# A second routing's exponential as a power of e on GpSimd, and silu's table loaded ahead of the convolution

## The chip, the cores and the metric

The kernel runs on all 8 cores of one Trainium2 chip, one launch, no exchange between cores. The metric is the device time in microseconds of the slowest core. Engines are named as in the profile: PE is TensorE (PEld its weight loads), DVE is VectorE, ACT is ScalarE, POOL is GpSimd, SP is SyncE, which issues the DMAs.

## The reference

The input x is 4 x 512 x 128, the context 4 x 32 x 128, all in fp32. Four layers follow each other, each with a residual and a layer norm of its input:

```
x = x + attention(norm(x), ctx)          # 16 heads, 32 keys
x = x + ffn0(norm(x))                    # 8 experts 128x128, softmax router, top 2 renormalised
x = x + memory(ctx, norm(x))             # old half of the context through a strided convolution, rest shifted
x = x + ffn1(norm(x))                    # 8 experts, silu(x w1) * (x w3), then w2; H = 176
```

The last layer is the one that the change is about:

```
scores = softmax(xf @ w_router.T)                   # 8 experts
expert_weights, expert_indices = top_k(scores, 2)   # not renormalised
h = silu(einsum('td,edh->eth', xf, w1)) * einsum('td,edh->eth', xf, w3)
y = einsum('eth,ehd->etd', h, w2)
out = sum of expert_weights * selected y
```

## The kernel before, in words

Each core owns 256 rows of x, as two tiles of 128 rows, TAIL and HEAD, which are worked on in that order (`ORDER`). Every engine has its instructions written out by hand, in one block for each engine, and runs them in program order; semaphores alone connect the engines. The order of the work is therefore the order of the lines in each block.

The stages are: norm and attention; second norm, routing `route(0)` and eight experts; third norm and the memory layer, where HEAD gets four convolution matmuls (L874) on `convZ` (copied from PSUM by ACT, L418) and both tiles get a shift matmul; fourth norm, routing `route(1)` and the gated expert layer.

The gated layer works on hidden units of all experts in eleven chunks of 128. PE runs `first(c)` (L900) for c = 0 to 10. A chunk is two products, with w1 and w3, each in three passes over high and low parts (L704, L705, L708), 128x128 by 128x256. After chunk 0 PE computes the router's logits (`route_logits`, L893), after chunk 4 (`GATE_AT`) it runs `spread_gates()` (L913), which waits for `gate_ready[1]` and transposes gate_wide (L917). Chunks from the seventh on reuse PSUM banks and wait for `gated_ready`, the DVE product of an earlier pair. Then `second(c)` (L920) runs the second layer, for the eleven chunks in the order `SECOND`: the first six in three passes, with a wait for `hidden_lo`, the other five as plain fp32 (L923).

ACT runs `silu(c)` (L425, activation L427) for each chunk, and in between `split(n)` (L429, activation L431), the high part of a hidden pair. DVE runs `route(1)` (L484), then `gate_in(n)` (L673, silu times the w3 product, `gated`) and `weigh(n)` (L678, times the gate, `hidden`). POOL runs `deviation(k)` (L302, operation L306), which computes 1/sqrt(variance) as a power of -0.5, `low_part` (L308, operation L310) for weights, and the low parts of the hidden pairs (L353).

`route(1)` on DVE: scaled logits (L496), the eight largest (L499), `below` = logits minus the largest (L502), which signals `below_ready[1]`; a copy and two match_replace (L505, L509); then a wait for `ex_ready[1]`, the sum `total` (L513), `picked` (L515), the reciprocal `inv` (L518) and gate_wide (L529), which signals `gate_ready[1]`. The exponential between `below` and `ex` is `exponentials(1)` on ACT (L366, activation L368), on 128 partitions with 2 tiles of 8 + 2 columns, 128x20.

On ACT the order before the layer is: `high_part` of w2 (L359), the wait for the convolution's transposed block and the copy to convZ (L418), `x_high(1)` (L364), the copy to xc1T (L422), `exponentials(1)`, then the silus. Exp and silu lie in different tables of ACT; the loads of tables (ACT_TABLE_LOAD) are put in by the compiler ahead of the activation that needs another table.

On POOL the queue behind `low_part` of the second piece of w3 is: wait for `gate_ready[1]`, `low_part` of w2, the three low parts of hidden pairs. At its head stand memsets, first minus_half (L313), then those that build the identity (L314, L315), which DVE and PE use.

```
                pool.tensor_tensor(rstd[:, k, at], mean_var[:, k, at, 1], minus_half[:, at], ALU.pow)
```

Of the kernel before, what the change touches and what calls it, by code (L numbers as in the profile page):

```python
# [14 lines left out]
def block_program(nc, x_rows, qk_pack, bias_rows, vo_pack, ffn0_pack, be, conv_pack, ctx_rows, w13_pack, w2_pack, out):  # L15
    f32 = mybir.dt.float32
    f32r = mybir.dt.float32r
    ALU = mybir.AluOpType
    ACT = mybir.ActivationFunctionType
# [6 lines left out]
    P = 128  # L26
    D = 128
    TILES = x_rows.shape[1] // D
# [8 lines left out]
    E = be.shape[0]  # L37
# [11 lines left out]
    TOP = 2  # L49
# [28 lines left out]
    with es:  # L78
        def sb(name, shape, dt=f32):
            return es.enter_context(nc.sbuf_tensor(name, shape, dt))  # L80

        def sem(name):
            return es.enter_context(nc.semaphore(name))

        def flat(v):
            names = " ".join("abcd"[:len(v.shape) - 1])
            return v.rearrange(f"p {names} -> p ({names})")
# [13 lines left out]

        idle_operand = sb("idle_operand", [P, S], f32r)
        minus_half = sb("minus_half", [P, TILES])
        scratch = sb("scratch", [P, 2])


# [55 lines left out]
        below = [sb(f"below{k}", [P, TILES, E + TOP]) for k in range(2)]  # L162
        ex = [sb(f"ex{k}", [P, TILES, E + TOP]) for k in range(2)]
# [72 lines left out]
        below_ready = [sem(f"below_ready{k}") for k in range(2)]  # L236
        ex_ready = [sem(f"ex_ready{k}") for k in range(2)]
# [31 lines left out]
        @block.sync  # L269
        def _(sp):  # L270
            sp.dma_start(flat(x[:, :, :]), x_rows).then_inc(ld_x, 16)
            sp.dma_start(qk_in[:, :], qk_pack).then_inc(ld_qk, 16)

            sp.wait_ge(ld_x, 16)
            sp.dma_start(vo_in[:, :], vo_pack).then_inc(ld_vo, 16)
            sp.wait_ge(rows_zeroed, 1)
            sp.dma_start(rows[0:1, :], bias_rows).then_inc(ld_rows, 16)
            sp.dma_start(ffn0_in[:, :], ffn0_pack).then_inc(ld_ffn0, 16)
            sp.dma_start(w13_in[:, 0, :], w13_pack[:, 0:EH]).then_inc(ld_w1, 16)
            sp.dma_start(w13_in[:, 1, :], w13_pack[:, EH:2 * EH]).then_inc(ld_w3, 16)  # L280
            sp.dma_start(w2_in[:, :], w2_pack).then_inc(ld_w2, 16)
            sp.dma_start(flat(conv_w[:, :, :]), conv_pack).then_inc(ld_conv, 16)

            sp.wait_ge(pads_zeroed, 2)
            sp.dma_start(be_pad[0:E, :], be).then_inc(ld_be, 16)
            sp.dma_start(ctx_pad[0:CTX, :], ctx_rows).then_inc(ld_ctx, 16)

            sp.wait_ge(yT_ready, 1)
            sp.dma_start(out, yT[:, :]).then_inc(stored, 16)
            sp.wait_ge(stored, 16)  # L290

        @block.gpsimd
        def _(pool):
            own = [0]

            def link(ins):

                own[0] += 1
                ins.then_inc(pool_step, 1)
                pool.wait_ge(pool_step, own[0])  # L300

            def deviation(k):  # L302

                for n, at in enumerate([slice(t, t + 1) for t in ORDER] if k in BY_TILE else [slice(0, TILES)]):
                    pool.wait_ge(var_ready[k], n + 1 if k in BY_TILE else TILES)
                    pool.tensor_tensor(rstd[:, k, at], mean_var[:, k, at, 1], minus_half[:, at], ALU.pow).then_inc(rstd_ready[k], 1)  # L306

            def low_part(part, whole, at, high_ready, low_ready, n=1):  # L308
                pool.wait_ge(high_ready, n)
                pool.tensor_tensor(part[lo][:, at], whole[:, at], part[hi][:, at].bitcast(f32), ALU.subtract  # L310
                                   ).then_inc(low_ready, 1)

            pool.memset(minus_half[:, :], -0.5)  # L313
            link(pool.memset(diagonals[:, :], 0.0))  # L314
            pool.affine_select(out=diagonals[:, :], in_=diagonals[:, :], compare_op=ALU.not_equal, fill=1.0, base=P - CTX,  # L315
                               pattern=[[-1, 2 * P]], channel_multiplier=1).then_inc(ident_ready, 1)
            pool.memset(ones[:, :], 1.0).then_inc(ones_ready, 1)
            pool.memset(be_pad[:, :], 0.0).then_inc(pads_zeroed, 1)
            pool.memset(ctx_pad[:, :], 0.0).then_inc(pads_zeroed, 1)
            deviation(0)  # L320

            pool.wait_ge(xn_ready[0], TILES)
            pool.wait_ge(masks_ready, 1)
            pool.wait_ge(KT_lo, 1)
            pool.tensor_tensor(K_all[lo][:, :, :], KT_p[lo][:, :].bitcast(f32).unsqueeze(1).broadcast_to([P, H, NKEY]),
                               head_mask[:, :].unsqueeze(2).broadcast_to([P, H, NKEY]), ALU.mult).then_inc(K_all_lo, 1)
            pool.wait_ge(ld_x, 16)
            pool.wait_ge(ld_vo, 16)
            pool.tensor_tensor(x_bo[:, :, :], x[:, :, :], bo_rows.unsqueeze(1).broadcast_to([P, TILES, D]), ALU.add
                               ).then_inc(x_bo_ready, 1)  # L330
            link(pool.memset(place_conv[:, :], 0.0))
            pool.memset(place_conv[0:1, P - COMP:P], 1.0).then_inc(places_ready, 1)
            pool.memset(convZ[:, :, :], 0.0).then_inc(convZ_zeroed, 1)
            for n, at in enumerate(PIECES0):
                low_part(ffn0_p, ffn0_in, at, ffn0_hi, ffn0_lo, n + 1)

            pool.wait_ge(ld_w1, 16)
            pool.tensor_copy(w1_p[hi][:, PIECES[0]], w13_in[:, 0, PIECES[0]]).then_inc(w1_first_hi, 1)
            deviation(1)
            low_part(w1_p, w13_in[:, 0, :], PIECES[0], w1_first_hi, w1_lo)  # L340
            pool.wait_ge(weight_ready, 1)
            low_part(w1_p, w13_in[:, 0, :], PIECES[1], w1_hi, w1_lo)
            low_part(w3_p, w13_in[:, 1, :], PIECES[0], w3_hi, w3_lo, 1)
            deviation(2)
            deviation(3)

            pool.wait_ge(xn_ready[NORM[1]], TILES)
            low_part(w3_p, w13_in[:, 1, :], PIECES[1], w3_hi, w3_lo, 2)
            pool.wait_ge(gate_ready[1], 1)
            low_part(w2_p, w2_in, PIECES[0], w2_hi, w2_lo)  # L350
            for n in range(len(SPLIT)):
                pool.wait_ge(hidden_hi, n + 1)
                pool.tensor_tensor(hidden_p[lo][:, PAIRS[n], :], hidden[:, PAIRS[n], :],  # L353
                                   hidden_p[hi][:, PAIRS[n], :].bitcast(f32), ALU.subtract).then_inc(hidden_lo, 1)

        @block.scalar
        def _(act):
            def high_part(part, whole, at, ready):
                act.activation(part[hi][:, at], whole[:, at], ACT.Copy).then_inc(ready, 1)  # L359
# [3 lines left out]
                    act.wait_ge(xT_psum[k], turn(t))  # L363
                    act.activation(xT_p[k][hi][:, cols(t)], ps_xT[t][:, 0:P], ACT.Copy).then_inc(xT_hi[k], 1)  # L364

            def exponentials(k):  # L366
                act.wait_ge(below_ready[k], 1)
                act.activation(flat(ex[k][:, :, :]), flat(below[k][:, :, :]), ACT.Exp).then_inc(ex_ready[k], 1)  # L368


            act.wait_ge(seed_ready, 1)
# [25 lines left out]
            x_high(0)  # L397
            act.wait_ge(ld_w3, 16)
            high_part(w3_p, w13_in[:, 1, :], PIECES[0], w3_hi)
            exponentials(0)  # L400
            high_part(w3_p, w13_in[:, 1, :], PIECES[1], w3_hi)

            act.wait_ge(weight_ready, 1)
# [9 lines left out]
                        act.activation(gate0T[0:E, :], ps_gate0T[0:E, 0:S], ACT.Copy).then_inc(gateT_ready, 1)  # L413
            act.wait_ge(ld_w2, 16)
            high_part(w2_p, w2_in, PIECES[0], w2_hi)
            act.wait_ge(convZ_psum, 1)
            act.wait_ge(convZ_zeroed, 1)
            act.activation(convZ[:, :, P - COMP:P], ps_convZ[:, 0:CTX].rearrange("p (c j) -> p j c", j=CONV), ACT.Copy  # L418
# [1 line left out]
            x_high(1)  # L420
            act.wait_ge(xcT_psum, TILES)
            act.activation(xc1T[:, :], ps_xcT[:, 0:S], ACT.Copy).then_inc(xcT_ready, 1)  # L422
            exponentials(1)

            def silu(c):  # L425
                act.wait_ge(h_psum, c + 1)
# [577 lines left out]
```

## Time and the profile before

| what | us |
|---|---|
| median of 2 runs | 46.53 (46.51 to 46.55) |
| profiled execution, its own time | 45.84 |
| its span, slowest core (core 0) | 44.1 |
| spans of the 8 cores | 43.3 to 44.1 |
| PE busy | 38.5 (87% of the span) |
| DVE busy | 28.7 (65%) |
| POOL busy | 23.5 (53%) |
| ACT busy | 19.6 (44%) |

The span goes from the first to the last instruction on a core; the time of an execution has more around it. Busy times overlap. A matmul's duration includes its way through the pipeline, so successive matmuls start closer together than they last.

### The profile page before, as it was taken

The numbers are of one execution on the slowest core, as the hardware profiler recorded it, in microseconds if no ns is written. First come the engines' busy times: TensorE is split into PE (matmuls) and PEld (weight loads), VectorE is DVE, ScalarE is ACT, GpSimd is POOL, SyncE is SP. The second block draws the span as 40 slices with busy tenths as digits, with TensorE's granted clock in tenths as the row PEclk, the third lists the DMA queues.
The fourth block names the chain that finished last, engine by engine and source line by source line (L and its number), as shares of the span: only waits on it lengthen the run. The fifth ranks groups of instructions, "written<-read, shape, count | busy, mean of one in ns | idle before, by whom it ended". The sixth has DMA issues, their size and how long they took to land.

```text
span 44.1 us, 796 instructions; the slowest of 8 cores (43.3 to 44.1 us)
## 1 busy us (share of the span) xinstructions
PE 38.5 (87%) x257; PEld 33.6 (76%) x257; DVE 28.7 (65%) x114; ACT 19.6 (44%) x52; POOL 23.5 (53%) x33
## 2 busy tenths in 40 slices
PE   0999893989999999999999999699999999999600
PEld 0998662667987958878998985599999999899200
DVE  2857793596054878999686698529469999980000
ACT  3940280025804638379961002506994898200200
POOL 4707209928993079529994346920492299920000
PEclk9999999999999999999999999999999999999999
DMA  0279289998999952000000000000000000000012
GB/s 0 56 212 30 74 330 341 235 225 210 307 307 317 286 228 62 0 7 0 0 0 0 0 0 0 0 7 0 0 0 0 15 0 0 0 0 0 0 37 82
DMA packets 1350, 3.71 MB, mean 84 GB/s; under 512 B 169, under 2 KB 578, under 8 KB 1346
## 3 DMA queue, kind: packets, MB, share of 16 engines
q1 hardware_dynamic: 1346, 3.66, 30.4%
q8 instruction: 2, 0.03, 0.3%
q14 instruction: 2, 0.02, 0.1%
HBM read 3.53 MB, written 0.13 MB: 83 GB/s over the span
## 4 chain that ended last, share of the span: by engine, by line
PE 70%; DMA 15%; DVE 5%; ACT 2%; issue 1%
DMA vo_in<-vo_pack 10%; PE banks L704 8%; PE banks L708 8%; PE banks L705 7%; PE bank L923 5%; DMA x<-x_rows 5%; PE banks L850 4%; PE banks L773 4%; PE bank L704 4%; PE bank L708 3%; PE bank L705 3%; PE banks L874 2%; PE banks L813 2%; PE banks L821 2%; DVE negmax L577 2%; PE bank L885 2%
## 5 line engine op out<-in xcount | busy, mean ns | idle before, releaser
L310 POOL TENSOR_TENSOR w_lo<-w_in,w_hi 128x768 fp32r<-128x768 f32 (+1 forms) x5 | 8.6, 1725 | 4.3 <-DVE gate_wide L529 2.5
L306 POOL TENSOR_TENSOR rstd<-mean_var,minus_half 128x1 f32<-128x1 f32 (+1 forms) x7 | 4.0, 572 | 5.5 <-DVE mean_var L461 5.5
L704 PE MATMUL banks<-x1T_hi,w_hi 128*128 128x256 f32 x22 | 6.4, 292 | 0.4 <-ACT x1T_hi L364 0.4
L708 PE MATMUL banks<-x1T_lo,w_hi 128*128 128x256 f32 x22 | 6.2, 283 | 0.0
L705 PE MATMUL banks<-x1T_hi,w_lo 128*128 128x256 f32 x22 | 6.1, 280 | 0.0
L714 PE MATMUL banks<-idle_operand 128*128 128x256 f32 x17 | 4.2, 411 | 1.2 <-DVE idle_operand L534 1.2
L353 POOL TENSOR_TENSOR hidden_lo<-hidden,hidden_hi 128x512 fp32r<-128x512 f32 x3 | 3.8, 1289 | 1.7 <-ACT hidden_hi L431 1.7
L704 PEld LDWEIGHTS banks<-x1T_hi,w_hi 128*128 128x128 f32 x22 | 4.1, 188 | 0.6 <-ACT x1T_hi L364 0.6
L714 PEld LDWEIGHTS banks<-idle_operand 128*128 128x128 f32 x17 | 3.6, 307 | 1.2 <-DVE idle_operand L534 1.2
L675 DVE TENSOR_TENSOR gated<-banks,silu_h 128x512 f32<-128x512 f32 (+1 forms) x6 | 3.8, 640 | 1.1 <-ACT silu_h L427 1.0
L705 PEld LDWEIGHTS banks<-x1T_hi,w_lo 128*128 128x128 f32 x22 | 4.2, 190 | 0.0
L708 PEld LDWEIGHTS banks<-x1T_lo,w_hi 128*128 128x128 f32 x22 | 4.1, 188 | 0.0
L682 DVE TENSOR_TENSOR hidden<-bank,gated 128x512 f32<-128x512 f32 (+1 forms) x6 | 3.8, 640 | 0.1
L427 ACT ACTIVATE silu_h<-banks 128x256 f32<-128x256 f32 x11 | 3.5, 383 | 0.3 <-PE banks L708 0.3
L310 POOL TENSOR_TENSOR ffn_lo<-ffn_in,ffn_hi 128x512 fp32r<-128x512 f32 (+1 forms) x2 | 2.7, 1354 | 1.1 <-DVE ffn_hi L586 1.1
L359 ACT ACTIVATE w_hi<-w_in 128x640 fp32r<-128x640 f32 (+1 forms) x4 | 3.1, 778 | 0.0
L923 PE MATMUL bank<-hidden,w_in 128*128 128x256 f32 x10 | 2.5, 379 | 0.0
L850 PE MATMUL banks<-weighted,diagonals 128*128 128x128 f32 x16 | 2.3, 275 | 0.0
L431 ACT ACTIVATE hidden_hi<-hidden 128x512 fp32r<-128x512 f32 x3 | 1.9, 632 | 0.6 <-DVE hidden L682 0.6
L850 PEld LDWEIGHTS banks<-weighted,diagonals 128*128 128x128 f32 x16 | 2.1, 191 | 0.1
L456 DVE BATCH_NORM_STATS2 bn<-banks 128x6 f32<-128x128 f32 x4 | 1.2, 299 | 1.4 <-PE banks L796 0.7
L438 ACT ACTIVATE yT<-bank 128x256 f32<-128x256 f32 x1 | 0.4, 383 | 3.8 <-PE bank L923 3.8
(184 smaller groups left out, 100.2 us busy)
## 6 DMA issues: line engine op xcount, KB each, us to landing
w_in<-w_pack SPq DMA_DIRECT2D x3, 704.0 KB, 10.4
ffn_in<-ffn_pack SPq DMA_DIRECT2D x1, 520.0 KB, 5.2
vo_in<-vo_pack SPq DMA_DIRECT2D x1, 256.0 KB, 4.5
conv_w<-conv_pack SPq DMA_DIRECT2D x1, 256.0 KB, 11.5
qk_in<-qk_pack SPq DMA_DIRECT2D x1, 160.0 KB, 2.3
x<-x_rows SPq DMA_DIRECT2D x1, 128.0 KB, 2.2
out<-yT SPq DMA_DIRECT2D x1, 128.0 KB, 1.7
rows<-bias_rows SPq DMA_DIRECT2D x1, 1.0 KB
```

What stands on the lines that cost most here:

```text
L306: pool.tensor_tensor(rstd[:, k, at], mean_var[:, k, at, 1], minus_half[:, at], ALU.pow).then_inc(rstd_ready[k], 1)
L310: pool.tensor_tensor(part[lo][:, at], whole[:, at], part[hi][:, at].bitcast(f32), ALU.subtract).then_inc(low_ready, 1)
L353: pool.tensor_tensor(hidden_p[lo][:, PAIRS[n], :], hidden[:, PAIRS[n], :], hidden_p[hi][:, PAIRS[n], :].bitcast(f32), ALU.subtract).then_i ...
L427: act.activation(silu_h[:, c, :], h_bank(c, 0), ACT.Silu).then_inc(silu_ready, 1)
L675: dve.tensor_tensor(gated[:, PAIRS[n], :], h_banks(PAIRS[n], 1), silu_h[:, PAIRS[n], :], ALU.mult).then_inc(gated_ready, 1)
L682: dve.tensor_tensor(hidden[:, PAIRS[n], :], ps_gate[:, 0:S].unsqueeze(1).broadcast_to([P, width, S]), gated[:, PAIRS[n], :], ALU.mult).the ...
L704: pe.matmul(o, lhs[hi], rhs[hi], start=start, stop=False)
L705: pe.matmul(o, lhs[lo], rhs[hi], start=False, stop=False)
L708: return pe.matmul(o, lhs[hi], rhs[lo], start=False, stop=stop)
L714: pe.matmul(free_bank[:, 0:S], idle_operand[:, 0:P], idle_operand[:, :], start=True, stop=True)
L850: last = pe.matmul(ps_mix[t][:, 0:D], ident, weighted[:, t, e - DVE_E, :], start=(e == DVE_E), stop=(e == E - 1))
L923: pe.matmul(ps_y[:, 0:S], w2_in[:, P * c:P * c + P], hidden[:, c, :], start=False, stop=(c == SECOND[-1])).then_inc(y_psum, 1)
```

## The change

A tile `euler` of 128x20 is filled with e by POOL, right behind minus_half. The second routing's exponential is no longer an activation on ACT: POOL computes `ex[1]` as e to the power of `below[1]`, a tensor_tensor with ALU.pow, behind the last low part of w3. The first routing's exponential stays on ACT. ACT gets a silu on one column of a scratch tile behind the high part of w2 and ahead of the wait for the convolution's block; with it silu's table is loaded there.

```
+        euler = sb("euler", [P, TILES * (E + TOP)])
...
             pool.memset(minus_half[:, :], -0.5)
+            pool.memset(euler[:, :], math.e)
             link(pool.memset(diagonals[:, :], 0.0))
...
             low_part(w3_p, w13_in[:, 1, :], PIECES[1], w3_hi, w3_lo, 2)
+            pool.wait_ge(below_ready[1], 1)
+            pool.tensor_tensor(flat(ex[1][:, :, :]), euler[:, :], flat(below[1][:, :, :]), ALU.pow).then_inc(ex_ready[1], 1)
             pool.wait_ge(gate_ready[1], 1)
             low_part(w2_p, w2_in, PIECES[0], w2_hi, w2_lo)
...
-            def exponentials(k):
-                act.wait_ge(below_ready[k], 1)
-                act.activation(flat(ex[k][:, :, :]), flat(below[k][:, :, :]), ACT.Exp).then_inc(ex_ready[k], 1)
...
-            exponentials(0)
+            act.wait_ge(below_ready[0], 1)
+            act.activation(flat(ex[0][:, :, :]), flat(below[0][:, :, :]), ACT.Exp).then_inc(ex_ready[0], 1)
...
             high_part(w2_p, w2_in, PIECES[0], w2_hi)
+            act.activation(scratch[:, 0:1], scratch[:, 1:2], ACT.Silu)
             act.wait_ge(convZ_psum, 1)
...
             act.activation(xc1T[:, :], ps_xcT[:, 0:S], ACT.Copy).then_inc(xcT_ready, 1)
-            exponentials(1)
```

## Rows read from the trace of the kernel before

**Rows 1.** The head of the page.

```profile
span 44.1 us, 796 instructions; the slowest of 8 cores (43.3 to 44.1 us)
```

**Rows 2.** Busy us and instructions in stretches; PEclk is the granted clock.

```profile
core 0: us, PE busy (x) PEld busy (x) DVE busy (x) ACT busy (x) POOL busy (x), PEclk, DMA share, GB/s
28.00:36.70 8.70, 8.70 (x74) 8.67 (x75) 6.32 (x22) 5.95 (x15) 4.43 (x4) 1.00 0.01 3
36.70:41.60 4.90, 4.77 (x30) 3.98 (x29) 2.72 (x6) 0.97 (x3) 2.10 (x2) 1.00 0.00 0
```

**Rows 3.** Timeline of ACT, 21 to 34 us: start, duration, operation, [idle before it].

```profile
21.93 0.83 ACT L359 ACTIVATE w_hi<-w_in 128x768 fp32r<-128x768 f32 x1
24.11 0.18 ACT L418 ACTIVATE convZ<-banks 128x16 f32<-128x16 f32 x1 [1.36 <-PE banks L870]
...
30.13 0.22 ACT L368 ACTIVATE ex<-below 128x20 f32<-128x20 f32 x1 [1.92 <-DVE below L502]
30.37 1.28 ACT L427 ACT_TABLE_LOAD   x1
31.66 1.49 ACT L427 ACTIVATE silu_h<-banks 128x256 f32<-128x256 f32 x5
```

**Rows 4.** Timeline of DVE, 29 to 33 us, same columns.

```profile
29.92 0.18 DVE L502 TENSOR_TENSOR below<-logits 128x20 f32<-128x20 f32 x1
...
30.51 0.16 DVE L513 TENSOR_REDUCE total<-ex 128x2 f32<-128x16 f32 x1
...
30.91 0.42 DVE L529 TENSOR_TENSOR gate_wide<-picked,inv 128x256 f32<-128x256 f32 x1
32.35 1.29 DVE L675 TENSOR_TENSOR gated<-banks,silu_h 128x512 f32<-128x512 f32 x2 [1.02 <-ACT silu_h L427]
```

**Rows 5.** Timeline of PE's weight loads, 32 to 38 us.

```profile
32.21 0.24 PEld L917 LDWEIGHTS bank<-diagonals,gate_wide 128*128 128x128 f32 x2
...
37.64 0.19 PEld L704 LDWEIGHTS bank<-hidden_hi,w_hi 128*128 128x128 f32 x1 [0.21 <-issue]
```

**Rows 6.** Timeline of all engines, 0 to 8 us.

```profile
0.74 0.10 POOL L313 MEMSET minus_half<- 128x2 f32 x1 [0.29 <-POOLq L994]
...
1.19 3.36 PE L714 MATMUL banks<-idle_operand 128*128 128x256 f32 x14 [1.19 <-DVE idle_operand L534]
...
2.92 0.49 DVE L456 BATCH_NORM_STATS2 bn<-x 128x6 f32<-128x128 f32 x2 [0.47 <-DMA x<-x_rows]
...
3.61 1.08 POOL L306 TENSOR_TENSOR rstd<-mean_var,minus_half 128x1 f32<-128x1 f32 x2 [1.44 <-DVE mean_var L461]
...
4.20 0.35 DVE L472 TENSOR_SCALAR xn<-x,mean_var,rstd 128x128 f32<-128x128 f32 x1 [0.29 <-POOL rstd L306]
...
4.66 0.14 PEld L723 LDWEIGHTS banks<-diagonals,xn 128*128 128x128 f32 x1 [0.41 <-issue]
...
7.46 0.30 PEld L735 LDWEIGHTS banks<-vo_in 128*128 128x128 f32 x2 [0.87 <-DMA vo_in<-vo_pack]
```

**Rows 7.** Timeline of all engines, 21 to 26.5 us, around the convolution.

```profile
24.35 1.16 PE L874 MATMUL banks<-conv_w,convZ 128*128 128x128 f32 x8
...
25.77 0.30 DVE L456 BATCH_NORM_STATS2 bn<-banks 128x6 f32<-128x128 f32 x1
```

**Rows 8.** POOL's groups by form: shapes, count | busy us, mean ns | idle before.

```profile
L310 POOL TENSOR_TENSOR w_lo<-w_in,w_hi 128x768 fp32r<-128x768 f32 x3 | 5.5, 1836 | 2.5 <-DVE gate_wide L529 2.5
...
L306 POOL TENSOR_TENSOR rstd<-mean_var,minus_half 128x1 f32<-128x1 f32 x6 | 3.3, 550 | 3.3 <-DVE mean_var L461 3.3
...
L306 POOL TENSOR_TENSOR rstd<-mean_var,minus_half 128x2 f32<-128x2 f32 x1 | 0.7, 706 | 2.2 <-DVE mean_var L461 2.2
```

**Rows 9.** Timeline of POOL, 27 to 36 us.

```profile
31.42 1.85 POOL L310 TENSOR_TENSOR w_lo<-w_in,w_hi 128x768 fp32r<-128x768 f32 x1 [2.54 <-DVE gate_wide L529]
34.98 1.29 POOL L353 TENSOR_TENSOR hidden_lo<-hidden,hidden_hi 128x512 fp32r<-128x512 f32 x1 [1.72 <-ACT hidden_hi L431]
```

**Rows 10.** The chain that ended last, 23.5 to 33 us: start, us, what.

```profile
26.31 0.47 PE bank L714 x4
```

More of the change, by code:

```diff
@@ L1 @@
+import math
 import concourse.bass as bass
@@ L103, in block_program @@
         minus_half = sb("minus_half", [P, TILES])
+        euler = sb("euler", [P, TILES * (E + TOP)])
         scratch = sb("scratch", [P, 2])
@@ L313, in _ @@
             pool.memset(minus_half[:, :], -0.5)
+            pool.memset(euler[:, :], math.e)
             link(pool.memset(diagonals[:, :], 0.0))
@@ L348, in _ @@
             low_part(w3_p, w13_in[:, 1, :], PIECES[1], w3_hi, w3_lo, 2)
+            pool.wait_ge(below_ready[1], 1)
+            pool.tensor_tensor(flat(ex[1][:, :, :]), euler[:, :], flat(below[1][:, :, :]), ALU.pow).then_inc(ex_ready[1], 1)
             pool.wait_ge(gate_ready[1], 1)
@@ L364, in x_high @@
                     act.activation(xT_p[k][hi][:, cols(t)], ps_xT[t][:, 0:P], ACT.Copy).then_inc(xT_hi[k], 1)
-            def exponentials(k):
-                act.wait_ge(below_ready[k], 1)
-                act.activation(flat(ex[k][:, :, :]), flat(below[k][:, :, :]), ACT.Exp).then_inc(ex_ready[k], 1)
             act.wait_ge(seed_ready, 1)
@@ L399, in _ @@
             high_part(w3_p, w13_in[:, 1, :], PIECES[0], w3_hi)
-            exponentials(0)
+            act.wait_ge(below_ready[0], 1)
+            act.activation(flat(ex[0][:, :, :]), flat(below[0][:, :, :]), ACT.Exp).then_inc(ex_ready[0], 1)
             high_part(w3_p, w13_in[:, 1, :], PIECES[1], w3_hi)
@@ L415, in _ @@
             high_part(w2_p, w2_in, PIECES[0], w2_hi)
+            act.activation(scratch[:, 0:1], scratch[:, 1:2], ACT.Silu)
             act.wait_ge(convZ_psum, 1)
@@ L422, in _ @@
             act.activation(xc1T[:, :], ps_xcT[:, 0:S], ACT.Copy).then_inc(xcT_ready, 1)
-            exponentials(1)
             def silu(c):
```

## The prediction

> **What bounds the kernel now.** I read the head of the page first: the span of the slowest core is 44.1 us [rows 1], the same execution's own time is 45.84 us, so 1.74 us lie around the span. The median of the runs shown is 46.53 us, 0.69 us above the profiled one. I work out a difference on the trace and add it to both.
>
> Then the busy time of each engine in two stretches of the last third [rows 2]. From 28.00 to 36.70 us PE is busy for 8.70 of 8.70 us: these are the eleven first-layer chunks with the routing in between. From 36.70 to 41.60 us, the second layer, PE is busy for 4.77 of 4.90 us. Here PE sets the end; the other four engines have room. What ACT, DVE or POOL do there costs nothing until PE has to wait for it, and the change touches ACT and POOL.
>
> Next the timeline of ACT [rows 3]. It computes the second exponential at 30.13 us, in 0.22 us, loads silu's table at 30.37 us in 1.28 us, and then runs five silus in a row from 31.66 us, four of which had their chunk waiting. The timeline of DVE [rows 4] shows the price: DVE waits 1.02 us for silu before its first product at 32.35 us. So the load looks expensive. But the consumer on PE is far behind it: the seventh chunk needs that first product only after `spread_gates()` and the sixth chunk, and rows 2 have no idle PE.
>
> The one wait that matters is the gate. PE runs in program order, and after the fifth chunk it stands at `spread_gates()` (L913), which waits for `gate_ready[1]`. DVE makes gate_wide by 30.91 + 0.42 = 31.33 us [rows 4], and PE loads its first weight of that step at 32.21 us [rows 5]. The gate is thus 0.88 us early. That is all the cover that a slower exponential has.
>
> **The memset of e.** One memset more stands near the head of POOL's queue, ahead of the identity. The memset of minus_half in front of it took 0.10 us [rows 6]; 128x20 costs between 0.10 and, if it were not pipelined with its neighbour, 0.2 us. DVE, the first engine that needs both the identity and the input, sits idle for 0.47 us until x has landed at 2.92 us [rows 6]. Cost 0; without this cover it would be 0.1 us, and below nothing it can't go.
>
> **The table load ahead of the convolution.** The second `ACT.Copy` of w2 ends at 21.93 + 0.83 = 22.76 us, and convZ begins at 24.11 us after 1.36 us of idling [rows 3]. Into that gap go a load and a silu of one column. A load follows its predecessor at once (the exponential ends at 30.35, the load starts at 30.37), takes 1.28 us, and the activation behind it starts 0.01 us after it [rows 3]: 22.78 + 1.28 = 24.06, silu at 24.07. Successive short ACT instructions start at most one duration apart, for which I take about 0.11 us (five silus of 0.38 us in 1.49 us overlap by about 0.1 each): convZ at 24.18, 0.07 us late. The bounds are 0 (a silu that overlaps wholly) and 0.2 us (no overlap, 0.22 us as the exponential has). This delay is fully paid: the eight convolution passes start at 24.35 us, right after convZ's 24.29, and DVE's statistics of the last tile begin at 25.77 us, as soon as they are through [rows 7]; from there centring, rstd, transposition and first chunk follow each other. So +0.07 us. The Copy activations between here and the first silu need no other table: in the kernel before they follow the silu load too, and only one load is in rows 3.
>
> First what the trace shows: the load occupies 1.28 us and nothing idle lies behind it [rows 3]. The Trainium skill (ScalarE: Activation LUTs, What ACT_TABLE_LOAD costs) says that a drain of about 1.38 us belongs to each switch, some 2.66 us in all. By that page convZ would be late by 1.45 us instead of 0.07 and the sum would grow by 1.38 us. I go by the row, and keep the page's case as a rival.
>
> **The exponential on POOL.** What is removed: 0.22 us on ACT, whose result was there (30.35) before DVE wanted it (30.51) [rows 3, 4]. What is added: one tensor_tensor with ALU.pow on 128x20. The trace has pow in two shapes [rows 8]: six of 128x1 with a mean of 550 ns and one of 128x2 with 706 ns. The second column costs 156 ns. An ordinary subtraction of 128x768 takes 1836 ns, at most 2.4 ns per column. Pow is 65 times dearer per column, so a loop over columns with a long body fits these rows, and a fixed price doesn't. Bounds for 20 columns: 0.75 us, if beyond the second column each costs as in the subtraction (706 + 18 x 2.4 = 749 ns), and 7.06 us, if the two-column row is scaled whole (20 x 353). I take the measured step, which lies between them and is the only price of one more column: 550 + 19 x 156 = 3514 ns, 3.51 us.
>
> Its place: `below` is ready at 29.92 + 0.18 = 30.10 us [rows 4], 30.17 with the 0.07 from above. POOL is idle then (2.54 us before 31.42) and starts 0.09 us after what it waits for (gate_wide's end 31.33, w_lo at 31.42) [rows 9]. Pow runs from 30.26 to 33.77. DVE goes on 0.05 us after POOL (of the two rstd from 3.61 us, 1.08 us together, the first ends at 4.15; xn starts at 4.20, rows 6): `total` at 33.82. From the start of `total` to the end of gate_wide DVE takes 31.33 - 30.51 = 0.82 us [rows 4]: 34.64. PE's weight load follows 0.11 us after DVE (xn ends at 4.55, load at 4.66, rows 6): 34.75 against 32.21 before [rows 5]. PE is 2.54 us late there, of which 0.07 came with the convolution; the new PE stall is 2.47 us.
>
> What is queued behind the waiting instructions: on POOL only the low part of w2, which waits for the gate anyway. On DVE the whole route and then the first product; DVE is in order, so the products can't use the silus, which no longer wait for a table. On PE everything. After the stall the order is as before: first product at 34.6 us, ready at 34.64 + 0.65 = 35.29, while PE comes to the seventh chunk only after the gate's transposes and the sixth chunk, 0.8 us or more behind 34.75: met.
>
> **What is given back.** PE's weight loads have one hole of 0.21 us in the second layer, before 37.64 us [rows 5]: there PE waits for the low part of the hidden pair, and the chain POOL <- ACT <- DVE decides it (POOL idle for 1.72 us before 34.98, until hidden_hi) [rows 9]. DVE runs two products and the first hidden pair in a row, 0.645 us each (rows 4, 1.29 for two), without having to wait for a silu: 34.64 + 3 x 0.645 = 36.58 us against 32.35 + 3 x 0.645 = 34.29 before. That is 2.29 us later where PE is 2.54 late, so the chain gains 0.25 us on PE and the hole closes: -0.2 us.
>
> **Sum**: 0.07 + 2.47 - 0.2 = +2.34 us. The span becomes 46.4, the profiled execution 48.2, the median 46.53 + 2.34 = 48.9 us. In general the change costs (duration of pow) - 1.17 us once pow is longer than about 1.04 us. What a measurement of this kernel can tell from no change is about 2%, 0.93 us; that is passed when pow takes over 2.10 us.
>
> **Rivals.**
> (a) Pow is nearly flat in columns, up to 2.1 us. Then not slower. Mechanism: the fixed part dominates and further columns are streamed, as in the subtraction [rows 8]; at 0.75 us the gate is made by 30.26 + 0.75 + 0.05 + 0.82 = 31.88 us, ahead of PE's 32.28. PE never waits, the table load is gone from the silu chain, DVE's 1.02 us wait shrinks, the hole of 0.2 us closes: 46.53 + 0.07 - 0.2 = 46.4 us. It turns into my forecast's sign at 1.04 us. For it: two shapes are a thin base, and the step from one to two columns could hold a loop's start. Against it: the step is 156 ns, not 2.4. The Trainium skill (GPSIMD Engine Reference, Elementwise) gives about 2.6 cycles per element for tensor_tensor at 1.2 GHz, 2.2 ns; by it alone this rival would be the answer, and the trace's ordinary subtraction agrees while its pow doesn't. Even here the gain is 0.3%, since PE, not ACT, bounds the stage.
> (b) Pow's step halves with more columns, say unrolled by two: 706 + 18 x 78 = 2110 ns, +0.94 us, 47.5 us. This is the edge of "same", and my low end.
> (c) PE's clock falls in the hole. The idle matmuls at the start take 3.36 us for 14, 0.24 us each, the level of 1.2 GHz [rows 6]; the same ones later take 0.47 us for 4, 0.12 us each, 2.4 GHz [rows 10], after PE had been kept busy. The granted clock is 1.00 throughout [rows 2]. The longest hole after the rise that I find is 0.87 us before 7.46 [rows 6] and did no harm; mine is 2.5 us. If the passes behind mine ran at the lower level for as long as that row of the start lasts, 3.36 us, PE would do half of it, 1.7 us, less: 48.9 + 1.7 = 50.6 us.
> (d) The load costs more than its row shows, as by a drain: 48.9 + 1.38 = 50.3 us. Against it: rows 3.
> (e) The change doesn't do what it says: a table is loaded again before the first silu. ACT idles for 1.92 us before 30.13 [rows 3], longer than the load, and pow covers the rest: no change of the sum.
>
> **Chances.** Forecast, pow between 2.8 and 4.2 us: 0.76. (b), 2.1 to 2.8 us: 0.04. (a): 0.11. (c): 0.06. (d): 0.03. Slower by over 2%: 0.76 + 0.04 + 0.06 + 0.03 = 0.89. Within 2%: 0.10. Faster by over 2% would need 0.93 us out of a stage whose PE has 0.2 us to give: 0.01. The range goes from (b), 47.5, to (d), 50.3 us; it leaves out (a) and (c), 0.17, with the tails.
>
> **What the profile after would show.** Right: pow 128x20 of 3.2 to 3.8 us on POOL; DVE idle about 3 us before `total`, released by POOL; a PE hole of about 2.5 us before L917's weights; ACT's second load near 22.8 us, convZ at 24.2, silus running before 30.1; the hole before the third hidden chunk gone; matmuls behind the stall still 0.12 us apart. Wrong: a pow below 1.1 us, PE without a hole, or passes of 0.24 us after it.

## The result, and the profile after

The changed kernel takes 49.2 us in the median of 11 runs. In pairs on the same chips it stands at 1.073 of the kernel before, 95% interval 1.067 to 1.079: slower, and clear of noise. The forecast was 48.9 us from 46.53, a ratio of 1.051. The profiled execution takes 49.07 us, span 47.3 us, against 45.84 and 44.1 [rows 1].

The head of its page:

```profile
span 47.3 us, 798 instructions; the slowest of 8 cores (45.6 to 47.3 us)
...
PEclk9999999999999999999999999999955699999999
```

PEclk is the granted clock in tenths of full speed. Where the kernel before has 1.00 [rows 2], three slices here show 5, 5 and 6. The spans and mean granted clocks of the cores:

```profile
core 2: 46.3 us, clock 0.969
...
core 5: 47.3 us, clock 0.964
core 6: 45.6 us, clock 1.000
core 7: 45.7 us, clock 1.000
```

The program is the same on every core, yet there are three kinds. Cores 0, 1, 4 and 5 have 0.964 and are the slow ones, cores 2 and 3 have 0.97, cores 6 and 7 stay at 1.00. Here is core 5 on ACT, which answers to [rows 3]:

```profile
22.19 1.28 ACT L420 ACT_TABLE_LOAD   x1
23.48 0.20 ACT L420 ACTIVATE scratch<-scratch 128x1 f32<-128x1 f32 x1
23.59 0.17 ACT L423 ACTIVATE convZ<-banks 128x16 f32<-128x16 f32 x1
...
28.55 0.38 ACT L431 ACTIVATE silu_h<-banks 128x256 f32<-128x256 f32 x1 [0.88 <-PE banks L712]
```

The load, the silu of one column and convZ start 1.29 and 0.11 us after each other. The silus begin as soon as PE has a chunk. On POOL, answering to [rows 9], and on DVE, answering to [rows 4]:

```profile
29.64 3.54 POOL L354 TENSOR_TENSOR ex<-euler,below 128x20 f32<-128x20 f32 x1 [1.31 <-DVE below L506]
34.11 1.84 POOL L313 TENSOR_TENSOR w_lo<-w_in,w_hi 128x768 fp32r<-128x768 f32 x1 [0.94 <-DVE gate_wide L533]
```

```profile
33.21 0.17 DVE L517 TENSOR_REDUCE total<-ex 128x2 f32<-128x16 f32 x1 [3.15 <-POOL ex L354]
...
33.61 0.43 DVE L533 TENSOR_TENSOR gate_wide<-picked,inv 128x256 f32<-128x256 f32 x1
33.95 1.28 DVE L679 TENSOR_TENSOR gated<-banks,silu_h 128x512 f32<-128x512 f32 x2
```

Pow takes 3.54 us, DVE idles 3.15 us for it, and gate_wide ends 4.48 us after `below` (29.56 to 34.04) instead of 1.23 us. PE's weight loads on core 5, answering to [rows 5]:

```profile
34.09 0.27 PEld L921 LDWEIGHTS bank<-diagonals,gate_wide 128*128 128x128 f32 x2 [2.28 <-DVE gate_wide L533]
34.34 0.33 PEld L708 LDWEIGHTS banks<-x1T_hi,w_hi 128*128 128x128 f32 x1
34.55 0.33 PEld L709 LDWEIGHTS banks<-x1T_hi,w_lo 128*128 128x128 f32 x1
```

PE has a hole of 2.28 us, and behind it weight loads 0.21 us apart that last 0.33 us, where they were 0.12 apart and lasted 0.19. The busy times in stretches follow, with the granted clock in the column behind the engines, answering to [rows 2]. Core 5 comes first, right behind the hole and later, then core 6 right behind its hole:

```profile
34.40:37.40 3.00, 3.00 (x16) 3.00 (x15) 2.35 (x5) 0.95 (x3) 1.90 (x2) 0.50 0.02 5
37.80:44.50 6.70, 6.70 (x50) 6.12 (x48) 3.93 (x7) 2.45 (x6) 3.12 (x3) 1.00 0.00 0
```

```profile
34.40:37.40 3.00, 3.00 (x28) 3.00 (x28) 2.95 (x6) 2.04 (x5) 2.38 (x2) 1.00 0.03 5
```

After the same hole core 5 gets 16 passes done in 3.00 us at a granted clock of 0.50, which is the level of 1.2 GHz, and core 6 gets 28 done at 1.00, 2.4 GHz. PE is "busy" for 3.00 us on both: the busy share doesn't show it, the count and the clock do.

To measure without the scatter of the start (the DMAs), I take one stretch on each core: from the weight load of the convolution's transpose to the start of the last copy on ACT. The lines are of core 0 of the kernel before, then of core 6 and of core 5 of the changed one. The table has the profiled execution of each run; the runs e1 to e10 are the experiments below.

```profile
23.84 0.13 PEld L870 LDWEIGHTS banks<-diagonals,xn 16*128 16x128 f32 x1
...
41.53 0.38 ACT L438 ACTIVATE yT<-bank 128x256 f32<-128x256 f32 x1 [3.82 <-PE bank L923]
```

```profile
23.11 0.14 PEld L874 LDWEIGHTS banks<-diagonals,xn 16*128 16x128 f32 x1
...
43.00 0.38 ACT L442 ACTIVATE yT<-bank 128x256 f32<-128x256 f32 x1 [3.84 <-PE bank L927]
```

```profile
23.25 0.14 PEld L874 LDWEIGHTS banks<-diagonals,xn 16*128 16x128 f32 x1
...
44.57 0.38 ACT L442 ACTIVATE yT<-bank 128x256 f32<-128x256 f32 x1 [3.70 <-PE bank L927]
```

```
stretch, us            cores whose clock stays   others
before                 17.69 to 17.73            -
changed                19.89, 19.90              20.56 (cores 2, 3), 21.26 to 21.33 (0, 1, 4, 5)
e1_pow_only            19.82 to 19.86            21.27 (cores 1, 6)
e2_idle_fill           19.88 to 19.90            -
e3_pow16               19.25 to 19.27            -
e4_no_pow              17.47 to 17.59            18.01, 18.07 (cores 1, 0)
e5_hide                19.01 to 19.20            19.68, 19.69 (cores 5, 4)
e6_hide_second         18.81 to 18.99            -
e7_before_second       17.48 to 17.53            -
e8_unused_pow          18.20 to 18.22            -
e9_hide_early          18.51 to 18.54            -
e10_longer_hole         -                       21.21, 21.24 (6, 7), 21.83 to 22.07 (1, 2, 3, 5), 23.20, 23.23 (0, 4)
```

The change costs 2.2 us at a full clock and 3.6 us on the slowest cores. The difference, 1.4 us, goes with the fall of the clock; the experiment with the filled hole separates the two.

### The profile page after: what moved, and what is told of

Read it like the earlier page. It is cut to its first block, busy times and chain, and to the rows that moved or that the text cites. A ratio compares the mean times of both kernels' runs of the same rounds, so it can differ in the third digit from the quotient of the medians.

```text
span 47.3 us, 798 instructions; the slowest of 8 cores (45.6 to 47.3 us)
## 1 busy us (share of the span) xinstructions
PE 40.1 (85%) x257; PEld 35.8 (76%) x257; DVE 28.9 (61%) x114; ACT 20.0 (42%) x52; POOL 27.1 (57%) x35
## 4 chain that ended last, share of the span: by engine, by line
PE 53%; POOL 17%; DVE 12%; issue 7%; DMA 5%; ACT 1%; POOLq 0%
POOL ex L354 8%; PE banks L708 5%; PE banks L709 5%; PE banks L712 5%; DMA x<-x_rows 5%; PE bank L927 5%; PE banks L854 4%; PE bank L708 4%; PE banks L777 4%; POOL rstd L309 4%; POOL w_lo L313 3%; PE bank L709 3%; PE bank L712 3%; POOL K_all_lo L329 2%; DVE bn L460 2%
## 5 line engine op out<-in xcount | busy, mean ns | idle before, releaser
L708 PE MATMUL banks<-x1T_hi,w_hi 128*128 128x256 f32 x22 | 7.2, 325 | 0.4 <-ACT x1T_hi L370 0.4
L431 ACT ACTIVATE silu_h<-banks 128x256 f32<-128x256 f32 x11 | 4.2, 381 | 7.5 <-PE banks L712 7.5
L712 PE MATMUL banks<-x1T_lo,w_hi 128*128 128x256 f32 x22 | 6.8, 309 | 0.0
L709 PE MATMUL banks<-x1T_hi,w_lo 128*128 128x256 f32 x22 | 6.8, 309 | 0.0
L708 PEld LDWEIGHTS banks<-x1T_hi,w_hi 128*128 128x128 f32 x22 | 4.9, 221 | 0.6 <-ACT x1T_hi L370 0.6
L712 PEld LDWEIGHTS banks<-x1T_lo,w_hi 128*128 128x128 f32 x22 | 4.8, 220 | 0.0
L709 PEld LDWEIGHTS banks<-x1T_hi,w_lo 128*128 128x128 f32 x22 | 4.8, 220 | 0.0
L354 POOL TENSOR_TENSOR ex<-euler,below 128x20 f32<-128x20 f32 x1 | 3.5, 3537 | 1.3 <-DVE below L506 1.3
L921 PE MATMUL bank<-diagonals,gate_wide 128*128 128x128 f32 x2 | 0.7, 433 | 2.1 <-DVE gate_wide L533 2.1
L329 POOL TENSOR_TENSOR K_all_lo<-KT_lo,head_mask 128x512 fp32r<-128x512 f32 x1 | 1.0, 1048 | 2.1 <-DVE KT_lo L572 2.1
```

Source lines behind the costliest of these rows:

```text
L354: pool.tensor_tensor(flat(ex[1][:, :, :]), euler[:, :], flat(below[1][:, :, :]), ALU.pow).then_inc(ex_ready[1], 1)
L431: act.activation(silu_h[:, c, :], h_bank(c, 0), ACT.Silu).then_inc(silu_ready, 1)
L708: pe.matmul(o, lhs[hi], rhs[hi], start=start, stop=False)
L709: pe.matmul(o, lhs[lo], rhs[hi], start=False, stop=False)
L712: return pe.matmul(o, lhs[hi], rhs[lo], start=False, stop=stop)
```

## The experiments

**The power alone.** The power stays, the silu ahead of the convolution goes.

```
-            act.activation(scratch[:, 0:1], scratch[:, 1:2], ACT.Silu)
```

> The power of e stays on POOL, the silu ahead of the convolution is taken out, so the table is loaded in front of the first silu. My theory: the early load costs 0.07 us on the convolution and gains nothing, since the load lies under the 3.5 us of pow anyway. I measure the stretch from the weight load of the convolution's transpose (16x128) to the last copy on ACT: 17.7 us on all cores of the kernel before, 19.9, 20.6 or 21.3 us on those of the changed one. Here 19.8 us on cores whose clock stays, 21.2 us on the slowest, ratio to before 1.07 as the changed kernel. Rival: the early table load is a real part of the loss (a drain, a stall), then the stretch shrinks by 0.3 us or more; or it hides something, then the stretch grows by up to 1.3 us.

Median 48.82 us against 45.84 us of the kernel before in the same session; no interval could be formed. The stretch is 19.84 us and 21.27 us, 0.05 us less than with the early load. ACT on core 1:

```profile
23.25 0.18 ACT L422 ACTIVATE convZ<-banks 128x16 f32<-128x16 f32 x1 [1.35 <-PE banks L873]
...
27.36 1.28 ACT L430 ACT_TABLE_LOAD   x1
28.66 0.39 ACT L430 ACTIVATE silu_h<-banks 128x256 f32<-128x256 f32 x1
```

Without the exponential in between, the load comes by itself right behind the copy to xc1T (27.36 us) and is done before the first silu has its chunk: placing it by hand wasn't needed. The whole loss belongs to the power.

**The hole filled.** Nineteen idle matmuls, whose result nobody reads, stand ahead of PE's wait for the gate.

```
             def spread_gates():
+                keep_clock(bank[7], 19)
                 pe.wait_ge(gate_ready[1], 1)
```

> The changed kernel with 19 idle matmuls of 128x256 on PE in front of the wait for the gate, 19 x 0.117 = 2.2 us, which fills PE's hole of 2.3 us. My theory: the hole itself costs 2.2 us and the fall of PE's clock to half after it 1.4 us more on the slowest cores (21.3 against 19.9 us of the stretch). With the hole filled all cores keep a granted clock of 1.00 and a stretch of 19.9 to 20.0 us; ratio to before 1.045 to 1.055. Rival: the clock falls for a reason other than the hole (the die's state, load on the other engines); then some cores still show 0.96 and 21.3 us, ratio 1.07.

Ratio 1.044, interval 1.039 to 1.050; all 32 cores of its four executions have a mean clock of 0.997 or more. PE on core 1, in order of time:

```profile
31.71 2.44 PE L718 MATMUL bank<-idle_operand 128*128 128x256 f32 x19
34.04 0.44 PE L922 MATMUL bank<-diagonals,gate_wide 128*128 128x128 f32 x2
34.23 0.36 PE L708 MATMUL banks<-x1T_hi,w_hi 128*128 128x256 f32 x1
34.43 0.28 PE L709 MATMUL banks<-x1T_hi,w_lo 128*128 128x256 f32 x1
34.55 0.28 PE L712 MATMUL banks<-x1T_lo,w_hi 128*128 128x256 f32 x1
```

The gate comes no sooner, the stretch is 19.88 us on every core, and the passes behind are 0.12 us apart. Work that computes nothing makes the changed kernel faster, from 1.073 to 1.044. This separates the two costs: the wait, 2.2 us, and the clock, 1.4 us. The run without the early load (e1) was made on the same chip and has the mark of the fall on 10 of its 32 cores.

**Sixteen columns.** The second routing never reads the two columns behind each tile's eight.

```
-            pool.tensor_tensor(flat(ex[1][:, :, :]), euler[:, :], flat(below[1][:, :, :]), ALU.pow).then_inc(ex_ready[1], 1)
+            pool.tensor_tensor(ex[1][:, :, 0:E], euler[:, 0:TILES * E].rearrange("p (t e) -> p t e", t=TILES), below[1][:, :, 0:E],
+                               ALU.pow).then_inc(ex_ready[1], 1)
```

> The changed kernel with pow on 16 columns instead of 20: the second routing sums only the eight logits of each tile, so the two columns of each tile beyond them are never read. My theory, a fixed part and 156 to 157 ns for each column: pow takes 550 + 15 x 157 = 2.90 us, PE's hole shrinks from 2.28 to 1.65 us, and the stretch of cores whose clock stays from 19.9 to 19.3 us. Whether the clock still falls after a hole of 1.65 us I leave open: if it does, the slowest stretch is 20.7 us and the ratio 1.06; if not, 1.035. Rival: pow works in blocks or has a fixed cost (3.5 us again, nothing changes).

Ratio 1.029, interval 1.022 to 1.037. The group of pow on POOL, and PE's weight load behind the hole, both core 4:

```profile
L354 POOL TENSOR_TENSOR ex<-euler,below 128x16 f32<-128x16 f32 x1 | 2.9, 2904 | 1.3 <-DVE below L507 1.3
```

```profile
33.29 0.20 PEld L922 LDWEIGHTS bank<-diagonals,gate_wide 128*128 128x128 f32 x2 [1.65 <-DVE gate_wide L534]
```

With [rows 8] there are now four widths: 550 (1 column), 706 (2), 2904 (16), 3537 ns (20). Each further column costs 156 to 158 ns, a straight line from 1 to 20. The hole shrank by 0.63 us, the stretch by 0.63 us. And after a hole of 1.65 to 1.74 us no core of 32 lost its clock, so four columns less bring 2.0 us on the slowest cores.

**No power at all.** ACT computes a silu in place of the exponential, so the gates are other numbers.

```
-            pool.wait_ge(below_ready[1], 1)
-            pool.tensor_tensor(flat(ex[1][:, :, :]), euler[:, :], flat(below[1][:, :, :]), ALU.pow).then_inc(ex_ready[1], 1)
...
+            act.wait_ge(below_ready[1], 1)
+            act.activation(flat(ex[1][:, :, :]), flat(below[1][:, :, :]), ACT.Silu).then_inc(ex_ready[1], 1)
```

> The early table load stays, the power is taken out, and ACT computes a silu of below in place of the exponential, in the same shape and from the table that is already loaded; the gates are therefore other numbers than the reference's. It shows what the change would be worth if the exponential were free of both pow and a table. My theory: PE bounds this stage, so the freed 1.28 us of ACT gain only the hole of 0.2 us in the second layer, against 0.07 us at the convolution: stretch 17.55 to 17.65 us (before 17.7), ratio 0.995 to 1.00. Rival: the table load before the silus was on the path of the kernel before; then the stretch falls by 0.5 to 1.2 us, ratio 0.975 to 0.99.

Ratio 0.993, interval 0.988 to 0.998, stretch 17.48 us. Taken together, the early load and the freed ACT are worth 0.22 us on PE's chain, 0.07 us more than the better end of what was expected, and no more. Were the exponential free, the change would gain 0.7%. The rival, a table load on the path, wanted 0.5 us or more and is out. ACT on core 4 shows that the activations behind the one-column silu use its table:

```profile
22.03 1.28 ACT L418 ACT_TABLE_LOAD   x1
23.32 0.20 ACT L418 ACTIVATE scratch<-scratch 128x1 f32<-128x1 f32 x1
23.43 0.16 ACT L421 ACTIVATE convZ<-banks 128x16 f32<-128x16 f32 x1
...
29.44 0.22 ACT L427 ACTIVATE ex<-below 128x20 f32<-128x20 f32 x1 [1.92 <-DVE below L506]
29.56 0.64 ACT L431 ACTIVATE silu_h<-banks 128x256 f32<-128x256 f32 x2
```

**A power that nobody reads.** The kernel before, with the same pow into an unused tile.

```
+            pool.wait_ge(below_ready[1], 1)
+            pool.tensor_tensor(unused[:, :], euler[:, :], flat(below[1][:, :, :]), ALU.pow)
             pool.wait_ge(gate_ready[1], 1)
```

> The kernel before, the exponential still on ACT, with the same pow of 128x20 on POOL behind the last low part of w3, into a tile that nobody reads. It tells POOL's occupation from the wait for the result. My theory: pow ends at 33.8 us instead of POOL starting the low part of w2 at 31.4, so that ends at 35.6 instead of 33.3, and the chain of three low parts of hidden pairs starts 0.7 us later (35.7 against 35.0). PE keeps its first layer without a hole; in the second layer it waits about 0.7 us in all: stretch 18.4 us (before 17.7), clock 1.00, ratio 1.01 to 1.02. Of the 2.2 us that the changed kernel loses at a full clock, the wait for the result is then what costs. Rival: pow slows DVE or the low parts by sharing memory access, or PE's hole comes back; stretch 19 us or more.

Ratio 1.012, interval 1.007 to 1.017; stretch 18.20 us, 0.5 us above before where 0.7 was expected. POOL on core 4, then the holes in PE's weight loads of that core:

```profile
29.15 3.54 POOL L353 TENSOR_TENSOR unused<-euler,below 128x20 f32<-128x20 f32 x1 [1.31 <-DVE below L507]
32.66 1.86 POOL L312 TENSOR_TENSOR w_lo<-w_in,w_hi 128x768 fp32r<-128x768 f32 x1
34.48 3.79 POOL L358 TENSOR_TENSOR hidden_lo<-hidden,hidden_hi 128x512 fp32r<-128x512 f32 x3
```

```profile
35.89 0.19 PEld L709 LDWEIGHTS bank<-hidden_hi,w_hi 128*128 128x128 f32 x1 [0.20 <-issue]
37.14 0.19 PEld L709 LDWEIGHTS bank<-hidden_hi,w_hi 128*128 128x128 f32 x1 [0.47 <-issue]
```

The second layer of the kernel before has one hole of 0.21 us [rows 5]; here there are two, of 0.67 us together. So POOL's 3.5 us alone cost 0.5 us, through the low parts queued behind them, although the gate comes from ACT in time. This isn't a part of the 2.2 us: the changed kernel has no hole in the second layer, and its loss at a full clock is the wait for the gate alone, 2.47 us on PE less 0.27 us given back.

**The power hidden.** Pow works on 16 columns as in e3. DVE takes the two first products, which need no gate, ahead of its wait; PE transposes the gate after the eighth chunk.

```
-    GATE_AT = 4
+    GATE_AT = 7
...
+                if k == 1:
+                    gate_in(0)
+                    gate_in(1)
                 dve.wait_ge(ex_ready[k], 1)
```

> Pow on 16 columns as before; DVE takes the first two products of silu (which need no gate) ahead of its wait for the exponential, and PE transposes the gate after the eighth chunk instead of the fifth. My theory: what costs in the changed kernel is the place of the wait, not the 2.9 us themselves. PE has no hole in the first layer now and its clock stays at 1.00. The gate still comes 3 us later than in the kernel before (at about 34.0 against 31.3 us), so the first low part of a hidden pair ends at about 37.35 us, 0.6 us after PE wants it, and the next one 1.3 us later: stretch from the convolution's transpose to the last copy 18.5 us (before 17.7, changed kernel 19.9 to 21.3), ratio 1.015 to 1.02. Rival: the low parts wait for the gate so long that PE idles as much in the second layer as it did in the first: stretch 19.3 us or more.

Ratio 1.040, interval 1.035 to 1.046; stretch 19.02 us, where 18.5 was expected. With the same pow e3 has 19.26 us, so this order gains 0.24 us. The ratio is nevertheless above e3's: each of its six executions has cores with a mean clock of 0.95 to 0.96, by the other drop described at the end. In the next one the second layer's chunks also change order:

```
-    SECOND = (0, 1, 2, 3, 6, 7, 4, 5, 8, 9, 10)
+    SECOND = (0, 1, 6, 7, 2, 3, 8, 9, 4, 5, 10)
```

> The same with the second layer's chunks in the order 0 1 6 7 2 3 8 9 4 5 10, so that chunks in plain fp32 stand between the ones that wait for POOL's low parts. My theory: after the first wait for a low part PE then never waits again: stretch 17.9 to 18.0 us, ratio 1.00 to 1.01, no clear difference to the kernel before. Rival: the plain chunks' hidden pairs aren't ready either, since DVE is as late as POOL; stretch 18.4 us.

Ratio 1.029, interval 1.023 to 1.036; stretch 18.96 us, where 17.9 was expected. Both expectations missed. DVE on core 6 of the second one shows why:

```profile
33.21 0.43 DVE L537 TENSOR_TENSOR gate_wide<-picked,inv 128x256 f32<-128x256 f32 x1
34.69 0.69 DVE L689 TENSOR_TENSOR hidden<-bank,gated 128x512 f32<-128x512 f32 x1 [1.05 <-PE bank L923]
35.30 0.68 DVE L682 TENSOR_TENSOR gated<-banks,silu_h 128x512 f32<-128x512 f32 x1
```

I had put the transposes behind one chunk too many, and the third product behind the hidden pair that waits for them. Both were mended:

```
-    GATE_AT = 7
+    GATE_AT = 6
...
-            weigh(0)
-            gate_in(2)
+            gate_in(2)
+            weigh(0)
```

> As the kernel with the reordered second layer and the two early products, but the gate is transposed after the seventh chunk instead of the eighth, and DVE takes the third product ahead of the first hidden pair. In that kernel DVE sat idle for 1.05 us before its first hidden pair, until PE came to the transposes, and the seventh to ninth chunk had to wait for the third product; the stretch was 18.96 us where 17.9 was expected. My theory: those two places were the miss. With both mended the first hidden pair is done at about 34.9 us instead of 35.4, the first low part at 37.0 instead of 37.4, and PE loses only some 0.2 us against the kernel before: stretch 17.9 us, ratio 1.00 to 1.01. Rival: the gate is simply too late and the low parts of the second layer keep PE waiting: stretch 18.5 us or more, ratio 1.015 or more.

Stretch 18.52 us: 0.44 us better, but the rival's number, not mine. No interval could be formed for this one, so the stretch decides. PE's weight loads on core 2:

```profile
33.65 0.20 PEld L923 LDWEIGHTS bank<-diagonals,gate_wide 128*128 128x128 f32 x2 [0.38 <-DVE gate_wide L537]
...
37.04 0.19 PEld L710 LDWEIGHTS bank<-hidden_hi,w_hi 128*128 128x128 f32 x1 [0.40 <-issue]
...
38.07 0.73 PEld L929 LDWEIGHTS bank<-hidden,w_in 128*128 128x128 f32 x4 [0.27 <-DVE hidden L689]
```

There are three holes, 1.05 us in all. A gate that is made 2.7 us late can be hidden in the first layer up to 0.38 us, but all hidden pairs depend on it, and in the second layer 0.67 us of waiting is left, where the kernel before has 0.21. None of the three orders tried makes the power free.

**The second layer's order in the kernel before.** Chunks 6 and 7, in plain fp32, go ahead of 2 and 3.

```
-    SECOND = (0, 1, 2, 3, 6, 7, 4, 5, 8, 9, 10)
+    SECOND = (0, 1, 6, 7, 2, 3, 4, 5, 8, 9, 10)
```

> The kernel before, with the second layer's chunks in the order 0 1 6 7 2 3 4 5 8 9 10 and nothing else. My theory: the hole of 0.21 us in front of the third hidden chunk goes, because the plain chunks 6 and 7 are ready at 37.4 us and fill it: stretch 17.5 us, ratio 0.993 to 0.998. It gives what the early table load gave without touching ACT. Rival: the hole moves to chunks 6 and 7 and nothing changes, 17.7 us.

Ratio 0.996, interval 0.992 to 1.000; stretch 17.48 to 17.53 us, and no hole is left in the second layer. It gives what the early load gave, without ACT. The interval just reaches no change, so the time doesn't show the gain by itself; the stretch is 0.2 us shorter on each core.

**A longer hole.** One more pow of 128x2 stands ahead of the real one.

```
             pool.wait_ge(below_ready[1], 1)
+            pool.tensor_tensor(unused[:, :], euler[:, 0:TILES], mean_var[:, NORM[1], :, 1], ALU.pow)
```

> The changed kernel with one more pow of 128x2 on POOL, into a tile that nobody reads, in front of the one that makes the exponential: the gate comes 0.6 to 0.7 us later and PE's hole grows from 2.3 to about 2.95 us. My theory: a longer hole brings PE's clock down on more cores. Stretch 20.6 us on cores whose clock stays, 22.0 us on the slowest; more than the share of the cores that the changed kernel shows at 0.964 to 0.972 (68 of 96), nearly all. Ratio 1.08 to 1.09. Rival: the fall has nothing to do with the length of the hole; then the share stays.

Ratio 1.074, interval 1.039 to 1.110, too wide to tell from the changed kernel; the stretch is what counts. The hole is 2.95 to 3.04 us. On no core of this execution did the clock stay: cores 6 and 7 (21.2 us, where 20.6 was expected at a full clock) are at 0.81 from 40 us on, by the other drop described at the end. Cores 1, 2, 3 and 5 have the 22.0 us expected of the slowest, but cores 0 and 4 need 23.2: they stay at 0.50 up to about 40.5 us. Core 5, stretches behind the hole:

```profile
34.90:37.40 2.50, 2.47 (x12) 2.48 (x13) 1.82 (x4) 0.47 (x2) 1.83 (x1) 0.50 0.03 7
37.80:44.50 6.70, 6.70 (x52) 6.52 (x52) 4.76 (x9) 2.89 (x8) 3.87 (x3) 0.98 0.00 0
```

I count cores over all executions with a profile. In the profiled executions of the changed kernel, e1 and e10 all twelve cores at 0.50 behind the hole have a mean clock of 0.963 or 0.964, or of 0.93 where it stayed low longer. The same mark, up to 0.965, is counted in the others; five cores of the changed kernel at 0.965 are left out, since their spans of 46.1 to 46.3 us are those of cores 2 and 3 above.

```
hole in PE, us      cores   with the mark   chip
none (e2)             32     0              that of e1
1.65 to 1.74 (e3)     32     0              that of e1
2.28 to 2.37 (e1)     32    10
2.28 to 2.37 (after)  96    39
2.95 to 3.04 (e10)    32    23              another
```

The kernel before, run beside the experiments, has the mark on 1 of 328 cores. That the hole brings the clock down is shown by e1, e2 and e3 on one chip. That the share rises further with its length rests on e10 alone, which ran on another chip. "Nearly all" was too much. The expectation had also counted both kinds of drop together, and 65 cores of the changed kernel lie between 0.964 and 0.972, not 68.

## Why the prediction came out as it did

- **What bounds.** Right: PE sets the end of this part, and the gate had some 0.8 us of cover (it is made 3.25 us later behind `below`, and PE is held up for 2.42 us). With an exponential that is free of both pow and a table the change gains only 0.22 us (e4).
- **The memset.** No cost seen; not tried by itself.
- **The early load.** Right: forecast +0.07 us, measured +0.05 (e1 against the changed kernel). The load takes 1.28 us and the next activation starts 0.01 us later, in the traces after, of e1 and of e4. The drain that the Trainium skill (ScalarE: Activation LUTs, What ACT_TABLE_LOAD costs) adds would have put convZ 1.4 us later; the trace disagrees, the measurement decides.
- **The price of pow.** Right: forecast 3.51 us, measured 3.54, and it is linear from 1 to 20 columns (e3). Rival (a), further columns nearly free, is out, and with it the 2.2 ns of the Trainium skill (GPSIMD Engine Reference, Elementwise) as a price of pow: that figure fits POOL's subtraction, 2.4 ns, while pow takes 156.
- **The place of the gate.** Right in size: forecast PE 2.54 us later, measured 2.47 (0.05 at the convolution; 4.71 us from `below` to the gate's weight load on core 6, 29.24 to 33.95, against 2.29 before). Given back: forecast 0.2, measured 2.47 - 2.20 = 0.27 us. So +2.20 us at a full clock where +2.34 was forecast.
- **The step that failed: the clock.** I took rival (c), "PE's clock falls in the hole", for 0.06 likely and left its 1.7 us out of the sum, since a hole of 0.87 us had done no harm. That was one core, and a hole a third as long as mine. The fall happened on 39 of 96 cores, and with it the sign of being wrong that the prediction had named: slow passes behind the hole, 0.21 us apart instead of 0.12. The metric is the slowest of eight, so one core in two or three is enough: eleven of the twelve profiled executions have such a core. On them it costs 1.42 us (21.3 - 19.9), and e2 takes just that away. The right sum was 2.2 + 1.4 = 3.6 us.
- **The time.** 48.9 us was said and 49.2 measured, and that it lies so near is luck. The forecast added 2.34 us to 46.53, the median of two runs. The two profiled executions differ by 49.07 - 45.84 = 3.23 us, and the ratio in pairs is 1.073 where 1.051 was forecast: the missing 1.4 us of the clock was in part covered by a high base. (The stretch grows by 3.6 us and the span by 3.2, since core 5 comes to the stretch 0.6 us earlier than core 0 did before.) The range held 49.2 because it was drawn up to a drain that no trace here shows.

## What to carry to other kernels

Price an elementwise operation on POOL from two widths of the same operation, never from another operation: here pow costs 65 times as much for each column as a subtraction. A wait on PE can have two prices, its length and the clock behind it. Where the metric is the slowest of many cores, a clock that falls on a third of them counts nearly as if it fell on all. If a late operand can't be avoided, cut it (four unread columns gave 2.0 us here) or fill PE's hole with idle matmuls; and before moving a load off an engine, look whether the engine that bounds the stage has ever waited for it.

## What the runs showed of the hardware that was not expected

- PE's clock fell from 2.4 to 1.2 GHz (granted 1.00 to 0.50) behind a hole of 2.3 us on some cores and not on others of the same execution, with hole and program alike, and on none of 32 cores behind 1.65 to 1.74 us. The slow passes don't always begin with the first one behind the hole. On core 5 they run from 34.3 to about 37.5 us. On core 1 of the changed kernel, whose hole ends at 34.12, the loads are still 0.12 us apart up to 34.88 and then 0.21 apart up to 38.1. On core 6 of e1 the fall comes 1.4 us behind the hole.
- A hole of that length isn't needed everywhere. The kernel before had a hole of 0.87 us on core 0 at 7.46 us that did no harm. On core 3 of e9, behind almost the same hole and with little work on PE around it, the granted clock was 0.50 from about 8 to 11 us, and the mean of that core 0.958. What tells the two apart stays open.

```profile
7.46 0.30 PEld L741 LDWEIGHTS banks<-vo_in 128*128 128x128 f32 x2 [0.82 <-DMA vo_in<-vo_pack]
...
8.00:11.00 3.00, 3.00 (x14) 2.66 (x13) 2.44 (x6) 0.54 (x2) 1.62 (x5) 0.50 0.99 266
```

- The granted clock reads 1.00 also from 1.20 to 4.50 us of the kernel before, where the idle matmuls are 0.24 us apart [rows 6]. At the start of these traces the spacing shows the level and the column doesn't, so "1.00 throughout" says nothing of the start; [rows 2] cover 28.00 to 41.60 us.
- There is another drop. Cores 2 and 3 of the changed kernel kept 1.00 behind the hole and went to 0.81 later, under dense work, and it cost 0.67 us (20.56 against 19.89). Core 2:

```profile
34.40:37.40 3.00, 3.00 (x29) 3.00 (x28) 2.95 (x6) 1.98 (x5) 2.38 (x2) 1.00 0.02 5
39.00:44.00 5.00, 4.69 (x25) 3.85 (x23) 1.93 (x4) 0.50 (x2) 1.32 (x2) 0.81 0.00 0
```

It also appears in e10 (cores 6 and 7) and, without a long hole, in e4 (cores 0 and 1, 18.0 us against 17.5) and e5 (cores 4 and 5, 19.7 us against 19.0). Each time it took two neighbouring cores, and the other two of their die were at 1.00 at that time. It isn't the change's: the kernel before, run beside e5, has pairs of cores at a mean clock of 0.96. Its cause stays open.
